# Four result banks, a shared router bank and written-out chunks in the experts' stage of a decoder layer

**Profiler page.** The page is one execution under the profiler, slowest core; times in us unless marked ns, Lnnn a source line. Parts: engine busy times, 40 slices in busy tenths (PEclk is TensorE's granted clock), DMA queues, the critical chain, the costliest instruction groups (busy, mean ns, idle before and its releaser), DMA issues. The chain is left out here.

```text
span 2112.8 us, 43964 instructions
## 1 busy us (share of the span) xinstructions
PE 2004.0 (95%) x15930; PEld 791.9 (37%) x15930; DVE 1727.5 (82%) x3041; ACT 1382.8 (65%) x2573; POOL 1501.0 (71%) x712
## 2 busy tenths in 40 slices
PE   7899999999999999999999999999999999598998
PEld 4542333333333333333333333333333322376766
DVE  5857888888888888888888888889898985488886
ACT  2307777777777777777777777777777777344443
POOL 0207989989999989898989898989898989100000
PEclk7858999999999999999999999999999999799999
DMA  3303232323241323232323232332322210200000
GB/s 114 102 23 86 73 99 55 110 48 111 48 115 43 114 45 111 44 114 52 106 68 91 64 93 74 81 82 73 85 74 65 76 22 6 65 11 21 10 10 11
DMA packets 112372, 142.35 MB, mean 67 GB/s; under 512 B 19103, under 2 KB 89073, under 8 KB 112161
## 3 DMA queue, kind: packets, MB, share of 16 engines
q1 hardware_dynamic: 81242, 74.75, 15.3%
q10 hardware_dynamic: 30278, 62.73, 8.8%
q0 software_dynamic: 640, 2.10, 0.2%
HBM read 76.75 MB, written 6.29 MB: 39 GB/s over the span
## 5 line engine op out<-in xcount | busy, mean ns | idle before, releaser
L576 POOL TENSOR_TENSOR x_weights<-x_weights,x_gate_T 128x1024 f32<-128x1024 f32 x576 | 1350.8, 2372 | 245.4 <-ACT x_weights L755 242.9
L755 ACT ACTIVATE x_weights<-x_ps_s 128x512 f32<-128x512 f32 x1664 | 903.6, 596 | 405.9 <-PE x_ps_s L1066 396.0
L805 DVE TENSOR_REDUCE x_top<-x_ps_r 128x2 f32<-128x800 f32 (+1 forms) x1024 | 990.8, 989 | 208.7 <-PE x_ps_r L1050 190.3
L1083 PE MATMUL x_ps_o<-x_weights,x_values 128*32 128x512 f32 x6656 | 886.9, 605 | 7.7 <-ACT x_o_sb L671 3.3
L1050 PE MATMUL x_ps_r<-x_k_aug,x_q_aug 57*128 57x400 bf16 (+1 forms) x2048 | 351.3, 338 | 1.1 <-DVE x_top L805 0.9
L1066 PE MATMUL x_ps_s<-x_q_aug,x_k_aug 60*128 60x256 bf16 x3328 | 326.5, 274 | 18.4 <-ACT x_weights L755 6.8
L1066 PEld LDWEIGHTS x_ps_s<-x_q_aug,x_k_aug 60*128 60x128 bf16 x3328 | 102.5, 94 | 630.6 <-ACT x_weights L755 504.3
L1020 DVE TENSOR_TENSOR x_weights<-x_weights,x_ps_g 128x1024 f32<-128x1024 f32 x256 | 310.1, 1211 | 20.2 <-ACT x_weights L755 10.6
L1412 POOL DMA_DIRECT2D out_dram<-moe_res x8 | 6.2, 774 | 292.8 <-DVE moe_res L1633 292.8
L1083 PEld LDWEIGHTS x_ps_o<-x_weights,x_values 128*32 128x32 f32 x6656 | 133.5, 108 | 195.8 <-issue 121.8
L1487 ACT ACTIVATE moe_hT<-moe_ps_h,moe_b 128x512 f32<-128x512 f32 x128 | 87.7, 685 | 137.0 <-PE moe_ps_h L1420 137.0
(11 more groups left out here) (181 smaller groups left out, 1469.5 us busy)
## 6 DMA issues: line engine op xcount, KB each, us to landing
x_k_aug<-x_k_part SPq DMA_DIRECT2D x896, 52.0 KB
x_nat<-in_mask_BxSxS_ik_dram ACTq DMA_DIRECT2D x16, 1601.0 KB, 6.6
x_nat<-in_fside_BxSxS_dram ACTq DMA_DIRECT2D x16, 1601.0 KB, 7.6
x_ctx_nat<-in_ctx_dram SPq DMA_DIRECT2D x16, 768.0 KB
x_q_aug<-x_q_part SPq DMA_DIRECT2D x224, 32.0 KB
x_q_aug<-x_top_part SPq DMA_DIRECT2D x192, 2.0 KB
x_dram<-x_weights ACTq DMA_DIRECT2D x8, 256.0 KB, 3.1
x_x_q<-x_dram SPq DMA_DIRECT2D x16, 128.0 KB, 2.2
```

The costliest lines, as they stand in the source:

```text
L576: pool.tensor_tensor(w[:, :, 0:SQ], w[:, :, SQ:], gate_T[:, t, :].unsqueeze(1).to_broadcast([P, HG, SQ]), ALU.mult)\
L755: act.activation(w[:, 2 * e:2 * e + 2, SQ:], ps_s[e][:, :].rearrange("p (h q) -> p h q", h=2), ACT.Exp).then_inc(exp_ready, 1)
L805: dve.tensor_reduce(top4[:, :, :].rearrange("p (e i) h -> p e i h", e=2)[:, :, j * QT + qt, part], bank_pair(m)[:, :, 0:PART[part]], AX_X, ...
L1083: last = pe.matmul(ps_o[32 * j:32 * j + 32, :], values[u][:, t, (DH + 1) * h:(DH + 1) * h + 32], ring(u, g, t)[:, place, :], start=(t == 0 ...
```

**Timings so far.**

| | us |
|---|---|
| median of 3 runs | 2113.82 |
| lowest, highest | 2110.36, 2114.55 |
| the profiled execution, own time | 2114.41 |
| its span in the trace | 2112.8 |
| TensorE (PE) busy in the span | 2004.0 (95%) |
| VectorE (DVE) busy | 1727.5 (82%) |
| ScalarE (ACT) busy | 1382.8 (65%) |
| GpSimd (POOL) busy | 1501.0 (71%) |

**Reference program.**

```python
def _L0_ffn_ref(x, router_W, router_b, sW1, sb1, sW2, sb2, eW1, eb1, eW2, eb2):
    E, K = 15, 3                                   # d = H = 128, n = 16 * 256 = 4096 rows
    shared = jax.nn.relu(xt @ sW1 + sb1) @ sW2 + sb2
    probs = jax.nn.softmax(xt @ router_W + router_b, axis=-1)
    top_p, top_i = jax.lax.top_k(probs, K)
    cw = jnp.zeros((n, E)).at[jnp.arange(n)[:, None], top_i].set(top_p)
    h = jax.nn.relu(jnp.einsum('nd,edh->neh', xt, eW1) + eb1)
    ye = jnp.einsum('neh,ehd->ned', h, eW2) + eb2
    routed = jnp.einsum('ned,ne->nd', ye, cw)
    return (shared + routed).reshape(b, l, d)

x = _layernorm(x + _L0_ffn_ref(x, ...), axis=-1)
```

**Change tried.** The second layer's results get four PSUM banks in place of two, and the waits on VectorE's reads are counted accordingly. The bank for them comes from the router's results, which now go into the bank of the sums, `ps_acc`; the shared job that writes this bank next waits until the router's results have been read. The six middle chunks are written out on TensorE, ScalarE and VectorE in place of the loop. The statistics and the normalization of the chunk to come stand one expert later in VectorE's order, and the multiply of the ties with the order of the experts is one instruction in place of four.

```diff
--- before.py
+++ after.py
@@ -1355,9 +1355,8 @@
         tied = s.sb("tied", [P, TT, E, E])
         rank = s.sb("rank", [P, TT, E])
         ps_x = s.ps("ps_x", [P, CH])
-        ps_r = s.ps("ps_r", [P, 512])
         ps_h = [s.ps(f"ps_h{u}", [P, CH]) for u in range(2)]
-        ps_y = [s.ps(f"ps_y{u}", [P, CH]) for u in range(2)]
+        ps_y = [s.ps(f"ps_y{u}", [P, CH]) for u in range(4)]
         ps_acc = s.ps("ps_acc", [P, CH])
 
         small_loaded = s.sem("small_loaded")
@@ -1422,7 +1421,7 @@
             def second(n, e, u):
                 pe.wait_ge(h_copied, n + 3)
                 pe.wait_ge(o_read, n + 1)
-                dst = ps_y[e % 2] if e < E else ps_acc
+                dst = ps_y[e % 4] if e < E else ps_acc
                 for t in range(TT):
                     tile = slice(t * P, (t + 1) * P)
                     last = pe.matmul(dst[:, tile], hT[e % 2][:, tile], w2[:, e, :], start=True, stop=e < E)
@@ -1439,7 +1438,7 @@
             def route(c, u):
                 pe.wait_ge(x2T_copied, c + 1)
                 for t in range(TT):
-                    last = pe.matmul(ps_r[:, t * E:(t + 1) * E], x2T[u][:, t * P:(t + 1) * P], w_router[:, :],
+                    last = pe.matmul(ps_acc[:, t * E:(t + 1) * E], x2T[u][:, t * P:(t + 1) * P], w_router[:, :],
                                      start=True, stop=True)
                 last.then_inc(router_ready, 1)
 
@@ -1455,6 +1454,8 @@
                         hidden(c * JOBS + (e + 1), e + 1, u)
                     elif prepare:
                         hidden(c * JOBS + JOBS, 0, 1 - u)
+                    if prepare and e == E:
+                        pe.wait_ge(shifted_ready, c + 2)
                     second(c * JOBS + e, e, u)
                     if e == 3:
                         turn_cw(c, u)
@@ -1474,9 +1475,8 @@
             pe.wait_ge(w_loaded, 16 * len(big))
             hidden(0, 0, 0)
             chunk(0, 0, True)
-            with pe.Fori(0, PAIRS) as i:
-                for u in range(2):
-                    chunk(i * 2 + (1 + u), 1 - u, True)
+            for c in range(1, chunks - 1):
+                chunk(c, c % 2, True)
             chunk(chunks - 1, 1, False)
 
         @block.scalar
@@ -1534,9 +1534,8 @@
             copy_x2T(0, 0)
             exponent(0)
             chunk(0, 0, True, first=True)
-            with act.Fori(0, PAIRS) as i:
-                for u in range(2):
-                    chunk(i * 2 + (1 + u), 1 - u, True)
+            for c in range(1, chunks - 1):
+                chunk(c, c % 2, True)
             chunk(chunks - 1, 1, False)
             root_sum(chunks - 1)
 
@@ -1575,7 +1574,7 @@
 
             def shift(c, base):
                 dve.wait_ge(router_ready, c + 1)
-                dve.tensor_tensor(logit[:, :, :], ps_r[:, 0:TT * E].rearrange("p (t e) -> p t e", t=TT),
+                dve.tensor_tensor(logit[:, :, :], ps_acc[:, 0:TT * E].rearrange("p (t e) -> p t e", t=TT),
                                   b_router[:, :].unsqueeze(1).to_broadcast([P, TT, E]), ALU.add).then_inc(step, 1)
                 dve.wait_ge(step, base + 4)
                 dve.tensor_reduce(peak[:, :], logit[:, :, :], AX_X, ALU.max).then_inc(step, 1)
@@ -1600,9 +1599,8 @@
                     dve.tensor_tensor(above[:, :, :, :], other, own, ALU.is_gt).then_inc(step, 1)
                 if stage == 3:
                     dve.wait_ge(step, base + 9)
-                    for t in range(TT):
-                        last = dve.tensor_tensor(tied[:, t, :, :], tied[:, t, :, :], earlier[:, :, :], ALU.mult)
-                    last.then_inc(step, 1)
+                    dve.tensor_tensor(tied[:, :, :, :], tied[:, :, :, :], earlier[:, :, :].unsqueeze(1).to_broadcast([P, TT, E, E]),
+                                      ALU.mult).then_inc(step, 1)
                 if stage == 4:
                     dve.wait_ge(step, base + 11)
                     dve.tensor_tensor(above[:, :, :, :], above[:, :, :, :], tied[:, :, :, :], ALU.add).then_inc(above_ready, 1)
@@ -1614,7 +1612,7 @@
                                              op0=ALU.is_lt, op1=ALU.mult).then_inc(cw_ready, 1)
 
             def variance_sum(c, u):
-                dve.wait_ge(o_read, c * JOBS + (JOBS + 2))
+                dve.wait_ge(o_read, c * JOBS + (JOBS + 4))
                 for t in range(TT):
                     last = dve.bn_stats(stats2[:, t, :], acc[u][:, t, :])
                 last.then_inc(fin_step, 1)
@@ -1642,19 +1640,19 @@
                     n = c * JOBS + e
                     dve.wait_ge(o_ready, n + 3)
                     if e:
-                        dve.wait_ge(o_read, n + 2)
+                        dve.wait_ge(o_read, n + 4)
                     for t in range(TT):
-                        last = dve.scalar_tensor_tensor(out=acc[u][:, t, :], in0=ps_y[e % 2][:, t * P:(t + 1) * P],
+                        last = dve.scalar_tensor_tensor(out=acc[u][:, t, :], in0=ps_y[e % 4][:, t * P:(t + 1) * P],
                                                         scalar=cw[u][:, t, e:e + 1], in1=acc[u][:, t, :],
                                                         op0=ALU.mult, op1=ALU.add)
                     last.then_inc(o_read, 1)
                     if e == 0 and not first:
                         variance_sum(c - 1, 1 - u)
-                    if prepare and e == 1:
+                    if prepare and e == 2:
                         variance(c + 1, 1 - u, ahead)
                     if e == 3 and not first:
                         normalize_sum(c - 1, 1 - u)
-                    if prepare and e == 4:
+                    if prepare and e == 5:
                         normalize(c + 1, 1 - u, ahead)
                     if prepare and e == 8:
                         shift(c + 1, ahead)
@@ -1662,14 +1660,14 @@
                         weigh(c + 1, 1 - u, ahead, e - 10)
                 n = c * JOBS + E
                 dve.wait_ge(o_ready, n + 3)
-                dve.wait_ge(o_read, n + 2)
+                dve.wait_ge(o_read, n + 4)
                 dve.tensor_tensor(acc[u][:, :, :], acc[u][:, :, :], ps_acc[:, :].rearrange("p (t d) -> p t d", t=TT),
                                   ALU.add).then_inc(o_read, 1)
                 if prepare:
                     weigh(c + 1, 1 - u, ahead, 5)
 
             dve.sem_inc(yin_free, 2)
-            dve.sem_inc(o_read, 2)
+            dve.sem_inc(o_read, 4)
             variance(0, 0, 0)
             dve.wait_ge(small_loaded, 16 * len(small))
             dve.wait_ge(set_up, 3)
@@ -1678,9 +1676,8 @@
             for stage in range(6):
                 weigh(0, 0, 0, stage)
             chunk(0, 0, True, first=True)
-            with dve.Fori(0, PAIRS) as i:
-                for u in range(2):
-                    chunk(i * 2 + (1 + u), 1 - u, True)
+            for c in range(1, chunks - 1):
+                chunk(c, c % 2, True)
             chunk(chunks - 1, 1, False)
             variance_sum(chunks - 1, 1)
             normalize_sum(chunks - 1, 1)
```

**Predicted.** The prediction took TensorE to be the limit in the experts' stage, the last 285 us. Its terms, 10.2 + 4.7 - 0.5 + 1.7 = 16.1 us less, gave 2097.7 us, 8 times in 10 between 2092 and 2106.

**After the run.** Faster: a run takes 0.65% less time than it did.

| | before | after |
|---|---|---|
| median of 6 runs, us | 2113.29 | 2098.97 |
| lowest, highest | 2109.55, 2114.55 | 2096.07, 2101.28 |
| the profiled execution's span | 2112.8 | 2097.6 |

The ratio is 0.9935, with a 95% interval of 0.9922 to 0.9947: 11 to 16.5 us less.

A forecast was written before the change was run, and what follows sets the result against it.

The forecast's parts named there:

- instructions not yet there: Chunk at the head of a new loop round: VectorE's stops in issue read as missing instructions after the jump back.
- the jumps: Middle chunks of the experts' stage: written out there are no jumps back, 10.2 us less (4.43 and 5.80).
- the pause in the six plain chunks: TensorE stands 0.79 us per plain chunk while VectorE normalizes; four banks hide it, 4.7 us less over six chunks.
- the first chunk: First chunk of the experts' stage: TensorE waits 1.70 us with both banks full; four banks hide it, 1.7 us less.
- The router's results in the bank of the sums and the single multiply: Router's results in the sums' bank and the single multiply for ties: said to lie off the path, no term.
- the later place counted as a cost: Normalizing one expert later brings the transposes that need it close to waiting: 0.5 us taken off the gain.
- The way to a slower kernel: All six written-out chunks pay 4.43 us for first-run code: 10.5 us slower, 2124 us; chance of slower 0.03.

**Why the prediction was right in its sum and wrong in one cause.**

**The main cause.** About half of the gain comes from writing out VectorE's six middle chunks: 8.75 of 16.45 us in the traces, and 6.7 us, by the medians, where nothing else was changed. Before, each of the two jumps back to the head of the loop cost 4.4 us: the chunk behind one took 37.69 and 37.58 us, a plain one (a middle chunk with no jump ahead of it) 33.26. VectorE stopped twice behind each jump, for 2.98 and 1.50 us and for 2.86 and 1.49, with nothing in the profile to wait for, and TensorE, with two result banks, stood 3.26 us behind it the first time. Besides and the earlier trace rows these rows of the kernel before show it:

```profile
1938.08 0.61 DVE L1647 SCALAR_TENSOR_TENSOR moe_acc<-moe_ps_y,moe_cw,moe_acc 128x128 f32<-128x128 f32 x2 [1.50 <-issue]
...
2006.81 0.61 DVE L1647 SCALAR_TENSOR_TENSOR moe_acc<-moe_ps_y,moe_cw,moe_acc 128x128 f32<-128x128 f32 x2 [2.86 <-issue]
...
2008.91 0.61 DVE L1647 SCALAR_TENSOR_TENSOR moe_acc<-moe_ps_y,moe_cw,moe_acc 128x128 f32<-128x128 f32 x2 [1.49 <-issue]
...
2039.58 0.69 DVE L1666 TENSOR_TENSOR moe_acc<-moe_acc,moe_ps_acc 128x512 f32<-128x512 f32 x1 [0.54 <-PE moe_ps_acc L1430]
```

The prediction read the stops as instructions not yet there. The DMA's record of the kernel before, from 1929 to 1943 us in 40 slices, fits that: three packets of a queue that carries instructions, one after the other.

```profile
GB/s 0 0 0 0 0 0 0 0 0 0 0 0 0 23 0 0 0 0 0 0 0 23 0 0 0 0 0 23 0 0 0 0 0 0 0 0 0 0 0 0
DMA packets 3, 0.02 MB, mean 2 GB/s; under 512 B 0, under 2 KB 0, under 8 KB 0
## 3 DMA queue, kind: packets, MB, share of 16 engines
q14 instruction: 3, 0.02, 0.6%
```

They start at about 1933.8, 1936.3 and 1938.7 us: the first within the first stop (1932.99 to 1935.97 us), the second just ahead of the second (1936.58 to 1938.08), the third just behind it; around a plain chunk's end this queue has one packet. With VectorE's chunks written out and the loops kept on TensorE and ScalarE, it has one packet in the same 14 us too, so the two further ones come with VectorE's jump. That VectorE waited for just these packets is read from the times, not tested. What was tested is where the stops come from: with VectorE alone written out in the kernel before they were gone (0.2 us the longest) and the kernel took 2107.9 us, against 2114.6 for the kernel before; with the loops put back on TensorE and ScalarE alone the changed kernel took 2100.9 us and 32.23 us per plain chunk, as with no loop at all. The Trainium skill states the rule in "Runtime: NRT & Kernel Launch", section "Instruction fetch mechanics": a taken branch to code outside the two pages that an engine holds makes it fetch the target page before it goes on. VectorE's traces agree, with 4.4 us of stop at each jump; the page gives no time. Why the jumps of TensorE and ScalarE show no such stop was not looked into.

**The sum, term by term.** The prediction had 2097.7 us, 16.1 less than before, and 2098.97 were measured. Its terms were 10.2 for the jumps, 4.7 less 0.5 for the pause in the six plain chunks, 1.7 for the first chunk. The traces, with the stretches of TensorE at half clock set apart, show 8.75, 6.25 and 1.45, together 16.45. The jumps were 37.69 - 33.26 and 37.58 - 33.26; the prediction took the second pair of chunks as a whole and so counted 1.48 us of half clock in its other chunk as jump. The pause was sized by the 0.79 us that TensorE stood idle; a chunk became 1.03 us shorter. That 16.1 lies so near 16.45 is in part luck: the jumps were put 1.45 and the first chunk 0.25 too high, the plain chunks 2.05 too low. The router's results in the bank of the sums and the single multiply, put at nothing, cost nothing that shows: a plain chunk took 32.28 us without the two and 32.23 with them, with two banks and the later place both times.

**The step that failed: the later place counted as a cost.** The prediction let the four banks hide the pause in the plain chunks and booked the later place of the normalization as a cost of 0.5 us. Four banks can hide it, but they were not needed. With the statistics and the normalization one expert later and nothing else changed (2109.68 us, against 2114.6 for the kernel before), the plain chunk took 32.28 us in place of 33.26; with everything of the change but only two banks (2096.32 us) it took 32.23. With four banks and the old place (2099.92 us) it was 32.22. Either does the work alone.

The reason can be read off the order. Before, VectorE normalized between its reads of experts 4 and 5, and the read of expert 5 was what TensorE needed for its second layer of expert 7. The profile puts the end of this pause (at 1983.25 us) to a relu, but that relu is the next expert's: the one needed had ended at 1981.44, while VectorE's read of expert 5 began only at 1981.99. In a later chunk the same pause is put to VectorE's read:

```profile
1981.99 3.58 DVE L1647 SCALAR_TENSOR_TENSOR moe_acc<-moe_ps_y,moe_cw,moe_acc 128x128 f32<-128x128 f32 x12
...
2055.57 1.13 PE L1428 MATMUL moe_ps_y<-moe_w,moe_hT 128*128 128x128 f32 x8 [0.66 <-DVE moe_acc L1647]
```

Later by one, the normalization holds up the read of expert 6, which TensorE needs only for the second layer of expert 8, and in between it turns the normalized input. In the kernel with the later place alone, the second row here begins with that read, and the third is the second layer of expert 8, with no pause before it:

```profile
1980.55 0.60 PE L1436 MATMUL moe_ps_x<-moe_ident,moe_x 128*128 128x128 f32 x4
1980.56 3.58 DVE L1647 SCALAR_TENSOR_TENSOR moe_acc<-moe_ps_y,moe_cw,moe_acc 128x128 f32<-128x128 f32 x12
...
1981.85 1.11 PE L1428 MATMUL moe_ps_y<-moe_w,moe_hT 128*128 128x128 f32 x8
```

The statistics were moved together with the normalization; which of the two counts was not tested apart. The prediction feared that the transposes would wait for the normalized input; they wait for nothing in the plain chunks. The one pause that came with the later place is 0.45 us in the first chunk, behind ScalarE's root. It goes with the old place, but the first chunk was no shorter then, 39.62 us against 39.36.

**What the four banks gave.** In the whole change, about 1.4 us in the traces: the first chunk took 39.36 us against 40.43 with two banks, the one behind it 32.22 against 32.55. The measured times don't show it: with two banks the kernel took 2096.32 us, with four 2098.97. The banks are worth more beside the loop: with the loops put back on all three engines and four banks kept, the kernel took 2103.98 us, and a jump cost 2.9 us, not 4.4.

**The first chunk.** The prediction had the banks hide the 1.70 us that TensorE waited there with both banks full. The chunk became 1.45 us shorter, and 1.07 of that went again when only the banks were taken back to two.

**Why 14.3 us were measured and not 16.45.** The interval, 11 to 16.5 us, just holds the sum of the traces. TensorE's clock also halved for a stretch in some chunks before and after the change, and before one such stretch (2002 to 2005 us) ran into VectorE's stop and cost nothing: TensorE then stood 1.52 us there in place of 3.26, and that chunk took 37.58 us, the other one behind a jump back, without it, 37.69. With the stops gone, a stretch costs TensorE time wherever it falls: a chunk with one took 33.88 us in place of 32.22. That this takes away part of the gain fits the kernel with VectorE alone written out, 6.7 us faster by the medians where its stops had cost 8.75; no run held the clock fixed.

**The way to a slower kernel**, stops in all code that runs for the first time, and so in all six written-out chunks, did not come: the longest stop of VectorE in issue in the changed kernel's middle chunks is 0.22 us.

**What to carry to other kernels.**

In a loop whose round runs tens of us, look at the first instructions behind the jump back on each engine apart: idle time in "issue" on one engine and none on the others says which one to write out; here it alone was enough. Before adding buffers against a short pause, see which read the stalled engine needs and what stands ahead of it: moving that work by one step did here in plain chunks what two more banks would have done. Of a sum over chunks, take the chunk times one by one, so that what the clock does in one of them is not put down to another cause.

**What the runs showed of the hardware.**

TensorE's granted clock fell to the lower of its two levels (0.50, 1.2 GHz of 2.4) in the middle of uninterrupted work. In the kernel with the loop on TensorE and ScalarE only (columns: the stretch, its length, the busy time of TensorE, its weight loads, VectorE, ScalarE and GpSimd with the instructions in brackets, then TensorE's granted clock, the share of the DMA engines and GB/s):

```profile
1988.00:1992.00 4.00, 4.00 (x22) 2.67 (x20) 3.75 (x9) 1.00 (x2) 0.00 (x0) 1.00 0.00 0
1992.00:1996.00 4.00, 4.00 (x14) 2.85 (x14) 1.91 (x3) 0.69 (x1) 0.00 (x0) 0.58 0.00 0
1996.00:2000.00 4.00, 4.00 (x23) 2.81 (x22) 3.64 (x18) 1.94 (x3) 0.00 (x0) 1.00 0.00 0
```

TensorE is busy for all of the 12 us and still runs 14 matmul records in the second stretch where it runs 22 and 23 beside it. In every profiled kernel of this study such a fall in the middle of work came at the end of a chunk, within 0.7 us of the start of VectorE's sum, so about where TensorE ends the 16 short matmuls of the shared job with the second biases (15 rows in half of them), and lasted 3 to 4 us; from one to four of an execution's seven chunk ends with a chunk behind them had it, the others of the same execution not. A chunk with it took 33.88 us in place of 32.22. Whether those short matmuls bring it about was not tried.
